# A third buffer for down weight pieces, quantising and widening dealt anew, and an own place for the loads of K2 slices

**Profiler page.** The page is one execution under the profiler, slowest core; times in us unless marked ns, Lnnn a source line. Parts: engine busy times, 40 slices in busy tenths (PEclk is TensorE's granted clock), DMA queues, the critical chain, the costliest instruction groups (busy, mean ns, idle before and its releaser), DMA issues. The chain is left out here.

```text
span 2987.9 us, 46799 instructions; the slowest of 8 cores (2932.7 to 2987.9 us)
## 1 busy us (share of the span) xinstructions
PE 2572.5 (86%) x13265; PEld 1229.9 (41%) x13504; DVE 1948.7 (65%) x3052; ACT 1786.9 (60%) x3051; POOL 717.2 (24%) x1186
## 2 busy tenths in 40 slices
PE   4899899999997998888898878997898658888876
PEld 2444444444443433333343334554454324444443
DVE  4488477777772447767777856654664357787664
ACT  5523244444443666556564257995798446799991
POOL 0000100000000331121111124333432255554323
PEclk9999999999998999989899989998999879999998
DMA  5556698788743563462635458979977789999876
GB/s 162 140 183 225 187 291 236 232 229 228 223 130 102 167 184 111 130 161 88 176 112 169 148 164 182 174 172 166 164 160 157 178 156 198 193 201 190 190 161 164
DMA packets 475325, 521.53 MB, mean 175 GB/s; under 512 B 340657, under 2 KB 382002, under 8 KB 455490
## 3 DMA queue, kind: packets, MB, share of 16 engines
q1 hardware_dynamic: 392338, 243.69, 34.9%
q0 software_dynamic: 82736, 274.84, 34.7%
HBM read 367.43 MB, written 102.76 MB: 157 GB/s over the span
## 5 line engine op out<-in xcount | busy, mean ns | idle before, releaser
L1582 ACT ACTIVATE eb<-psE 128x1024 bf16<-128x1024 f32 (+7 forms) x768 | 588.8, 774 | 235.7 <-PE psE L1498 229.4
L642 PE MATMUL psP<-xn,pw 128*128 128x512 bf16 x2509 | 552.4, 380 | 9.5 <-PEq L287 6.8
L910 PE MATMUL psU<-uxq,upw 128*128 128x512 bf16 x2002 | 486.6, 395 | 29.5 <-DMA uxq<-xq_h 19.7
L1526 PE MATMUL psD<-dn,aK 128*128 128x512 fp8e4 x1600 | 424.1, 388 | 23.5 <-DMA aK<-K_h 23.5
L642 PEld LDWEIGHTS psP<-xn,pw 128*128 128x128 bf16 x2560 | 251.0, 98 | 310.5 <-issue 10.0
L910 PEld LDWEIGHTS psU<-uxq,upw 128*128 128x128 fp8e4 x2048 | 205.8, 101 | 336.3 <-issue 140.1
L1591 ACT ACTIVATE P<-eb,R 128x128 bf16<-128x128 bf16 (+15 forms) x256 | 304.9, 1192 | 6.3 <-DVE eb L1636 4.3
L1494 PE MATMUL psE<-kg,qb 128*128 128x512 bf16 (+3 forms) x899 | 258.8, 348 | 57.0 <-ACT eb L1582 40.9
L1547 PE MATMUL psD<-wo,attO 128*128 128x512 bf16 x976 | 274.8, 385 | 36.8 <-DVE ogt L1676 22.1
L666 ACT COPY Xs<-psP 64x512 f32<-64x512 f32 x160 | 93.1, 582 | 284.6 <-DVE qkst L700 200.5
L1511 PE MATMUL psA<-vg,PT 128*128 128x129 bf16 x1632 | 189.5, 224 | 54.0 <-DMA PT<-P 53.8
(11 more groups left out here) (178 smaller groups left out, 4218.9 us busy)
## 6 DMA issues: line engine op xcount, KB each, us to landing
wst<-wffn POOLq DMA_DIRECT2D x32, 1024.0 KB, 7.2
w<-wffn SPq DMA_DIRECT2D x32, 1024.0 KB, 8.3
wsm<-wffn SPq DMA_DIRECT2D x32, 1024.0 KB, 8.1
upw<-w_h SPq DMA_DIRECT2D x128, 256.0 KB, 3.4
uw<-wffn POOLq DMA_DIRECT2D x128, 256.0 KB, 3.8
aK<-K_h POOLq DMA_DIRECT2D x29, 1024.0 KB, 7.9
pw<-wkq POOLq DMA_DIRECT2D x20, 1024.0 KB, 15.1
xt<-x SPq DMA_DIRECT2D x16, 1024.0 KB, 4.9
```

The lines of the kernel that those rows point to most:

```text
L642: op = e.matmul(psP[n % NP][:, :], wst[u % 3][:, ec, (i // 4) * 128:(i // 4 + 1) * 128], xn[:, ec, (i % 4) * 512:(i % 4 + 1) * 512], start ...
L910: op = e.matmul(psU[n % 3][:, :], upw[n % 4][:, f, :], xq[:, f, :], start=(f == 0), stop=(f == 15))
L1526: op = e.matmul(psD[n % 2][:, :], K2[v % 2][:, k, :], un[f"dn{eh}{k // 16}"][:, k % 16, :], start=(k == 0), stop=(k == 31))
L1582: e.activation(eb[c][t % (4 - c)][:, b * 128:(b + nb) * 128], psE[c][:, 0:nb * 128], AF.Exp, scale=ISQ, accum_out=Za[:, a:a + 1]).then_inc ...
```

**Starting point.**

| what | value |
|---|---|
| time, median of 3 | 2959.39 us (2958.53 to 3162.56) |
| profiled execution, its own time | 2989.46 us |
| its span | 2987.9 us (cores 2932.7 to 2987.9) |
| mean granted TensorE clock, by core | 0.954 to 0.965 |
| TensorE matmul busy | 2572.5 us, 86% |
| VectorE busy | 1948.7 us, 65% |
| ScalarE busy | 1786.9 us, 60% |
| GpSimd busy | 717.2 us, 24% |

**Reference program.**

```python
xn = _layernorm(x, axis=-1)                     # x: (8, 2048, 2048)
s = _L0_attn_ref(xn, Wq, Wk, Wv, Wo, ...)       # differential attention, 16 heads, two softmaxes
g = _silu(_L0_ffn_ref(xn, w_up, w_down))
return x + s * g

def hbitlinear(x, w, bits):
    xh = fwht(x)                                # Walsh-Hadamard transform over the last dimension
    xq = act_quant(xh, bits)                    # per token, by the largest magnitude, 8 bits
    wq = weight_quant(w)                        # ternary, scaled by the mean magnitude
    return jnp.einsum('bsh,oh->bso', xq, wq)

h = hbitlinear(hidden_states, w_up, ACT_BITS)   # 2048 -> 4096
h = jnp.square(jax.nn.relu(h))
out = hbitlinear(h, w_down, ACT_BITS)           # 4096 -> 2048
```

**Patch.** In the up stage the pieces of w_down have three load buffers in place of two; mx and diag share one buffer, with the waits moved to fit. The steps at which GpSimd, VectorE, ScalarE and SyncE quantise, widen and store the chunk before are dealt anew, and the scale is spread one tile earlier. In attention the load of a K2 slice is issued at a place of its own, one step after the last product that uses the slice in the same buffer, where it was issued behind a store two steps after it.

```diff
--- before.py
+++ after.py
@@ -710,7 +710,8 @@
     kst = [sem(f"u_ks{i}") for i in range(2)]
     w8, xq_h, K2_h = (g[n] for n in ("w8_h", "xq_h", "K2_h"))
     td, tc8, wcol, wmm, wrt, wrp = (sem("u_" + n) for n in ("td", "tc", "wc", "wm", "wt", "wr"))
-    tl, ts = ([sem(f"u_{n}{i}") for i in range(2)] for n in ("tl", "ts"))
+    tl = [sem(f"u_tl{i}") for i in range(3)]
+    ts = [sem(f"u_ts{i}") for i in range(2)]
     pre = sem("u_pre")
     wffn, un, hb = g["wffn"], g["units"], g["hb"]
     dm, th, oe, hbd, dl, kl, ost = (g[n] for n in ("dm", "th", "oe", "hbd", "dl", "kl", "ost"))
@@ -730,14 +731,14 @@
         K2s = [sb(f"uK2s{i}", [128, 4, 4, 128], BF16) for i in range(2)]
         xq = sb("uxq", [128, 16, 512], BF16)
         upw = [sb(f"upw{i}", [128, 16, 128], W8) for i in range(4)]
-        w32 = [sb(f"uw32{i}", [128, 512]) for i in range(2)]
+        w32 = [sb(f"uw32{i}", [128, 512]) for i in range(3)]
         w8i = [sb(f"uw8i{i}", [128, 512], I8) for i in range(2)]
         w8t = [sb(f"uw8t{i}", [128, 512], W8) for i in range(2)]
         dcol, rtmp = sb("udcol", [128, 1]), sb("urtmp", [1, 1])
         h2b = [sb(f"uh2b{i}", [128, 512]) for i in range(2)]
         ebuf = [sb(f"uebuf{i}", [128, 512]) for i in range(2)]
         acc = sb("uacc", [128, 2, 512])
-        mx, diag = sb("umx", [128, 512]), sb("udiag", [128, 512])
+        mx = diag = sb("umx", [128, 512])
         rm2 = sb("urm2", [128, 4])
         psU = [pt(f"psU{i}", [128, 512]) for i in range(3)]
         psH = [pt(f"psHu{i}", [128, 512]) for i in range(4)]
@@ -802,7 +803,7 @@
                     weights(n)
                     if n % NG == 1 and n > NG:
                         tokens(n // NG)
-                    if n >= 59 and (n - 59) % NG in (0, 1, 2, 3, 5, 7, 9, 11):
+                    if n >= 59 and (n - 59) % NG in (0, 1, 2, 4, 6, 7, 11, 13):
                         store(stored)
                         stored += 1
                 for m in range(stored, 32):
@@ -813,21 +814,21 @@
             @blk.gpsimd
             def _(e):
                 def load(j):
-                    if j >= 2:
-                        e.wait_ge(td, j - 1)
-                    e.dma_start(out=w32[j % 2][:, :], in_=wffn[32 + j // 4, :, 512 * (j % 4):512 * (j % 4 + 1)]
-                                ).then_inc(tl[j % 2], 16)
+                    if j >= 3:
+                        e.wait_ge(td, j - 2)
+                    e.dma_start(out=w32[j % 3][:, :], in_=wffn[32 + j // 4, :, 512 * (j % 4):512 * (j % 4 + 1)]
+                                ).then_inc(tl[j % 3], 16)
 
                 def save(j):
                     e.wait_ge(tc8, j + 1)
                     e.dma_start(out=w8[32 + j // 4, :, 512 * (j % 4):512 * (j % 4 + 1)],
                                 in_=w8t[j % 2][:, :]).then_inc(ts[j % 2], 16)
 
-                load(0)
-                load(1)
+                for j in range(3):
+                    load(j)
                 for j in range(128):
-                    if j + 2 < 128:
-                        load(j + 2)
+                    if j + 3 < 128:
+                        load(j + 3)
                     save(j)
                 for i in range(2):
                     e.wait_ge(ts[i], 16 * 64)
@@ -939,7 +940,7 @@
                         hadamard(n - 1)
                     if c and o == 20:
                         turn_max(c - 1)
-                    if c and o == 23:
+                    if c and o == 22:
                         spread_scale(c - 1)
                 def down(n):
                     i, eh = DOWN[n]
@@ -993,10 +994,10 @@
                     e.wait_ge(wrp, 2)
 
                 def ternary(j):
-                    e.wait_ge(tl[j % 2], 16 * (j // 2 + 1))
+                    e.wait_ge(tl[j % 3], 16 * (j // 3 + 1))
                     if j >= 2:
                         e.wait_ge(tc8, j - 1)
-                    e.activation(w8i[j % 2][:, :], w32[j % 2][:, :], AF.Copy,
+                    e.activation(w8i[j % 2][:, :], w32[j % 3][:, :], AF.Copy,
                                  scale=g["rwsd"][:, :]).then_inc(td, 1)
 
                 def sign(j):
@@ -1026,10 +1027,10 @@
                     if c and 11 <= o < 19:
                         magnitude(c - 1, 2 * (o - 11))
                         magnitude(c - 1, 2 * (o - 11) + 1)
-                    if c and o in (24, 25, 26, 27, 29, 31):
-                        convert(8 * (c - 1) + (24, 25, 26, 27, 29, 31).index(o))
-                    if c >= 2 and o in (1, 3):
-                        convert(8 * (c - 2) + 6 + o // 2)
+                    if c and o in (24, 25, 26, 28, 30, 31):
+                        convert(8 * (c - 1) + (24, 25, 26, 28, 30, 31).index(o))
+                    if c >= 2 and o in (3, 5):
+                        convert(8 * (c - 2) + 5 + o // 2)
                 def squash(k):
                     e.wait_ge(dm, k + 1)
                     if k == 0:
@@ -1098,7 +1099,7 @@
                 def fold(c):
                     e.wait_ge(mxs, 16 * c + 16)
                     if c:
-                        e.wait_ge(mt, c)
+                        e.wait_ge(rep, c)
                     e.tensor_tensor(mx[:, :], acc[:, 0, :], acc[:, 1, :], AO.max).then_inc(mxd, 1)
 
                 def scale(c):
@@ -1108,8 +1109,6 @@
                                            axis=AX, op=AO.max))
                     dve(e, e.tensor_scalar(m2, m2, 1e-5, None, AO.max))
                     dve(e, e.reciprocal(rm2[:, :], m2))
-                    if c:
-                        e.wait_ge(rep, c)
                     for i in range(4):
                         op = e.tensor_scalar(diag[:, i * 128:(i + 1) * 128], g["idf_s"][:, :],
                                              rm2[:, i:i + 1], 127.0, AO.mult, AO.mult)
@@ -1165,18 +1164,21 @@
                     pair(c, 4, 1, d)
                     join(c, 4, d)
                     scale(c - 1)
-                    outer(c, 0, 2)
-                    inner(c, 5, d + 2)
-                    quantise(c - 1, 0, 3)
+                    outer(c, 0, 1)
+                    pair(c, 5, 0, d + 1)
+                    quantise(c - 1, 0, 2)
+                    pair(c, 5, 1, d + 1)
+                    join(c, 5, d + 1)
+                    quantise(c - 1, 2, 3)
+                    outer(c, 1, 2)
+                    pair(c, 6, 0, d + 2)
+                    quantise(c - 1, 3, 4)
+                    pair(c, 6, 1, d + 2)
+                    join(c, 6, d + 2)
+                    quantise(c - 1, 4, 5)
                     outer(c, 2, 3)
-                    pair(c, 6, 0, d + 3)
-                    quantise(c - 1, 3, 4)
-                    pair(c, 6, 1, d + 3)
-                    join(c, 6, d + 3)
-                    quantise(c - 1, 4, 5)
-                    outer(c, 3, 4)
                     quantise(c - 1, 5, 6)
-                    outer(c, 4, 5)
+                    outer(c, 3, 5)
                     inner(c, 7, d + 5)
                     quantise(c - 1, 6, 8)
                 def gate(k):
@@ -1417,7 +1419,7 @@
                 e.dma_start(out=rrow[:, :], in_=g["rmsrd"][:, :]).then_inc(cst, 16)
                 values_in(NTD // 2)
                 values_in(NTD // 2 + 1)
-                stored = NTD
+                stored, fetched = NTD, NTD // 2 + 2
                 e31, e59, e63 = ends[31], ends[59], ends[63]
                 for s in range(O0 + 134):
                     if s < NT:
@@ -1430,10 +1432,11 @@
                     m, part = divmod(s - 17, 4)
                     if part == 0 and 0 <= m < 32:
                         store_att(m)
+                    while fetched < len(LAST) and ends[LAST[fetched - 2]] + 1 <= s:
+                        values_in(fetched)
+                        fetched += 1
                     while stored < 64 and ends[stored] + 2 <= s:
                         store_down(stored)
-                        if LAST[LOAD[stored]] == stored and LOAD[stored] + 2 < len(LAST):
-                            values_in(LOAD[stored] + 2)
                         stored += 1
                     if 4 <= s < 20 and s % 4 == 0:
                         down_weights(2 + (s - 4) // 8, (s // 4 - 1) % 2)
```

**Outcome.** Faster: a run takes 3.0% less time than it did.

The kernel after took 2879.93 us (median of 4 executions, 2873.52 to 3011.87), beside 2963.3 us for the kernel before on the same chip. The ratio is 0.970, with a 95% interval from 0.968 to 0.973: 3.0% faster, some 88 us by the ratio and 83 us by the two medians. Executions in which one die was disturbed are left out of every ratio and every mean here. The profiled execution after took 2877.89 us, the spans of its cores 2838.2 to 2876.3 us.

The account below looks back on a forecast made before the run. The prediction took the up stage as bound by TensorE, held up by ScalarE, which waited for loads of down weight pieces. Terms 25 + 15 - 5 + 10 = 45 us off 2959.4 gave 2914 us, range 2880 to 2950 us.

Parts of the forecast that it names:

- The third buffer: Up stage: each load one piece more lead; most of ScalarE's 115.1 us load waits go, 25 us of TensorE's waits too.
- The dealing: Up stage: new order of quantising and widening can turn some waits into waits for VectorE; 5 us taken off.
- TensorE's 44.1 us of waiting for ScalarE: Up stage: wait for uh2b before Hadamard products in a 575 us stretch; about 25 us expected to go.
- The fear of VectorE: Up stage: VectorE, busy 71%, fills the stage once it shrinks by little more than a tenth.
- The slices of K2: Attention: load issued a step earlier, not behind a store; 10 us of TensorE's 23.5 us wait reach the end.
- The clock: Up stage: TensorE idles less, so its granted clock comes back in part over some 450 us; 15 us gain.
- The way to no gain: Slices' loads wait in GpSimd's order ahead of the diagonals, VectorE bounds the up stage; ends at 2965 us.

**Why the prediction was wrong.**

The forecast was 2914 us, 45 us less than before, with a range that began at 2880. The measured median was 2879.93 us, 83 us below the kernel before on the same chip, and just below that range. The main cause of the outcome is that TensorE is no longer held up by ScalarE in the up stage, which took 580 us where it had taken 651; 71 of the 83 us by which the median core of the profiled executions became faster lie there. Two edits removed two different causes of that one wait. The third load buffer alone made the stage 42 us shorter, the new dealing of quantising, widening and storing alone 32 us, both together 71 us. In the whole time the buffer alone gave 31 us (ratio 0.990), the dealing alone 17 us and the slices' own place alone 18 us (0.994 each), which is 66 of the 88 us of the whole change.

The third buffer: the forecast gave it 25 us of waits of TensorE and 15 us of clock, 40 us. With the buffer alone ScalarE's waits for the loads fell from 115 to 12 us, TensorE's for ScalarE from 49 to 22.5, and TensorE's busy time from 585 to 573 us with the clock from 0.96 to 0.97; the stage became 42 us shorter, and the whole kernel 31 us. The mechanism held, and so did the size within that stage. The trace shows how a late side job becomes a late relu: ScalarE took its instructions in their order here, and a relu whose tile was complete before 1223.25 us began at 1228.46, behind a widening that had waited 6.47 us. The Trainium skill ("TensorE: Matmul & The Clock Gate", the section "Architectural detail: the array is 16× 32×32, not 1× 128×128") says that the queues of ScalarE and VectorE are strict first-in, first-out, and that TensorE's can only pull weight loads ahead; this trace agrees for ScalarE, with the relu just named.

The dealing: the forecast took 5 us off for it, since VectorE was expected to become the bound and new waits for it to arise. This is the step that failed. The dealing alone made the up stage 32 us shorter, gave 6 us back in the stretch with the down products behind it, and made the whole kernel 17 us faster. It removed a wait that the forecast had not looked for. ScalarE came to the widening of a slab before VectorE had quantised it and waited there, 34 us in all, and the relu of the tile stood behind; with the new dealing this wait is nothing. In the run with the buffer alone those waits are all still there (37 us), and one of 6.5 us held TensorE up for 3.2 us, after which sixteen matmuls took 5.3 us in place of 3.6. The forecast had put TensorE's 44.1 us of waiting for ScalarE down to the loads alone, yet the list of waits from which it took them had this row, too (core 0 before, 985 to 1560 us):

```profile
...
ACT uK2s L986 <- DVE uK2i L1124: 21.4, 9, 6.6
...
```

The total of the widening's wait does not measure what it costs TensorE: with VectorE's new order and the earlier spread alone the widening still waited 26 us, its longest wait went from 8.6 to 5.7 us in the median, and TensorE's waits for ScalarE had already fallen by 21 us. In the 32 us that the whole dealing took off the up stage TensorE's waits for ScalarE became 22 us shorter, those for the loads of tokens and w_up 9 us, and its busy time 11 us; 7 us of waiting for diag, which was asked for a tile earlier, stand against them. The fear of VectorE did not follow from its row either: at 71% busy the stage could shrink by up to 29% before VectorE filled it, and not by little more than a tenth. VectorE came to 88% in the second half of the stage, but the Hadamard products waited 0.3 us for it in the median.

No term stood for what two edits give together. Taken alone, buffer and dealing made the median core 32 and 17 us shorter in the mean over the executions, and together 66 us. One part of it is seen in the trace: the same 6.47 us of waiting in ScalarE held TensorE up for 5.5 us while the loads were late and for 3.2 us when they were not. That goes only for a few such waits, and the rest is not explained.

The slices of K2, whose loads are issued one step after the last use of the buffer and no longer behind a store: the forecast gave 10 us, because the softmax work on ScalarE was thought to bound part of these steps. Alone, the edit made the stretch of attention with the down products 26 us shorter and the whole kernel 18 us faster; in the whole change the stretch became 20 us shorter. Alone, the wait for slices fell from 25 to 4 us, and the clock rose from 0.95 to 0.97, with 10 us less of busy time. The mechanism was right and the size was off by half: of these 31 us, 18 reached the end, while the wait for the transposed P grew by 6 us, and the clock was left out of this term.

The clock: it was forecast to come back as the idle time goes, and it did, from 0.96 to 0.99 over the up stage, with TensorE's busy time down from 585 to 562 us for the same matmuls. The buffer alone brought 12 us of that, where 15 were forecast from rows of core 0, which had 0.94 over its up stage, while six of the other cores had 0.96 to 0.97. The Trainium skill ("TensorE: Matmul & The Clock Gate", the section "What's actually happening") has it that activity releases a throttle which otherwise leaves half the clock; the trace agrees, since after 3.17 us of idle time six matmuls took 0.39 us each, where they had taken 0.23, at a granted clock of 0.60.

The way to no gain that the forecast named, GpSimd held up by the slices' loads and VectorE as the new bound, did not come about. GpSimd waited 7.8 us in four places for the down products ahead of the slices' loads, and nothing in attention shows that this cost time.

What stays open: why the stretch with the fourteen down products takes 6 us more with the new dealing (126 us with the dealing alone, 122 with VectorE's part of it, 121 with the buffer alone, 120 before), of which 2 us lie ahead of the first product (6.1 us after the last matmul into psU, 3.9 before); and why two edits that add up in their stage, within 4 us, gave a ratio of 0.976 and not 0.984 in the whole time.

**What to carry to other kernels.**

When an engine that bounds a stage waits for another, read every row of waits of that other engine, and follow some of the waits in the timeline. Here the row with the most time (115 us for loads) explained about half of the wait, and a row of 21 us for quantising was passed over. The longest waits of two rows do not tell causes apart by themselves: TensorE's were 5.6 us on all cores before, and 5.6 us, too, on core 6 with the new dealing alone, where only load waits were left. A side job on an in-order engine must be dealt so that its input is ready when its turn comes, by one more buffer for a load (103 of 115 us of waits went) and by a later place for work that another engine feeds; each alone gave here about half of the gain in the stage. Idle time taken off TensorE brought more than its own length here, with the clock: in the up stage TensorE's waits for ScalarE and for loads fell by 46 us, and its busy time on the same matmuls by 23 us.

**What the runs showed of the hardware.**

All eight cores ran the up stage at the same time with the whole change, each granted 0.98 to 1.00 of the clock over it, and the core whose TensorE was 97% busy over 584 us was granted 0.98 to 1.00 in each quarter. Lower rates were seen behind idle time: 0.39 us for a matmul of 512 columns after 3.17 us without one, 0.23 us otherwise. The length of the gap does not settle it: on core 3 with the dealing alone, the sixteen matmuls that followed a gap of 2.05 us (at 1290 us) took 5.30 us, and those that followed one of 2.90 us (at 1535 us) took 3.62 us, as without a gap.
